# Cross-attention of a four-layer block: products with the values in runs of eight units, with twelve buffers of exponentials

**Trace summary.** One profiled execution on the slowest core, in us unless ns is written; L12 is line 12 of the kernel. 1 busy time (PEld: TensorE's weight loads), 2 busy tenths in 40 slices (PEclk: granted clock), 3 DMA queues, 4 the chain that ended last, 5 costly groups with the idle time before them and its releaser, 6 DMA issues. The chain is left out here.

```text
span 2369.6 us, 36586 instructions
## 1 busy us (share of the span) xinstructions
PE 1683.9 (71%) x11760; PEld 959.4 (40%) x11760; DVE 1586.1 (67%) x6679; ACT 943.5 (40%) x1801; POOL 240.1 (10%) x227
## 2 busy tenths in 40 slices
PE   5866400592826888883199991599999999974885
PEld 3544200251715555553156671244343343333553
DVE  5699999899656888844611116566776777617984
ACT  1444432351003666651221211156666666642332
POOL 2000000000000000000600005000000000004653
PEclk9756555696867999995599995589999999997998
DMA  3111110243010000005234202821231221000000
GB/s 127 59 52 56 60 60 28 85 157 130 1 61 11 7 10 10 2 1 184 101 131 126 81 22 76 170 58 24 45 81 23 45 46 23 1 10 28 10 9 18
DMA packets 92870, 132.23 MB, mean 56 GB/s; under 512 B 11784, under 2 KB 69698, under 8 KB 91294
## 3 DMA queue, kind: packets, MB, share of 16 engines
q1 hardware_dynamic: 84468, 109.76, 16.6%
q10 hardware_dynamic: 5168, 12.85, 1.4%
q0 software_dynamic: 3072, 7.53, 1.0%
HBM read 87.57 MB, written 43.40 MB: 55 GB/s over the span
## 5 line engine op out<-in xcount | busy, mean ns | idle before, releaser
L1216 DVE CUSTOM_DVE_ANT_0 xam_junk<-xam_s,xa_mask_q 128x512 bf16<-128x512 f32 x512 | 339.3, 689 | 151.2 <-PE xam_s L1121 150.0
L1289 ACT ACTIVATE xam_exp<-xam_s 128x512 f32<-128x512 f32 x512 | 301.3, 598 | 184.1 <-PE xam_s L1155 171.9
L1121 PE MATMUL xam_s<-xa_kT,xa_qT 96*128 96x512 bf16 x512 | 200.6, 394 | 13.4 <-DVE xam_max L1216 12.9
L1152 PE MATMUL xam_s<-xa_qT,xa_kT 99*128 99x512 bf16 x512 | 197.3, 385 | 8.6 <-ACT xam_exp L1289 8.4
L1155 PE MATMUL xam_s<-xa_mask_k,identb 128*128 128x512 bf16 x512 | 195.8, 382 | 0.0
L450 DVE TENSOR_TENSOR_SCAN cost<-m,cost,dist_chunk 128x33 f32<-128x33 f32 x576 | 163.9, 284 | 0.2 <-issue 0.2
L368 PE MATMUL ps_d<-xnT,ctxT 128*32 128x112 f32 (+4 forms) x3168 | 104.4, 308 | 68.9 <-ACT x_sb L518 38.5
L1216 DVE CUSTOM_DVE_ANT_0 l0m_junk<-l0m_s,l_tri_q 128x128 bf16<-128x128 f32 (+3 forms) x256 | 118.6, 487 | 44.7 <-PE l0m_s L1121 42.0
L1168 PE MATMUL xam_o<-xam_exp,xa_vt 128*32 128x512 f32 x1024 | 137.2, 605 | 0.0
L368 PEld LDWEIGHTS ps_d<-xnT,ctxT 128*32 128x32 f32 x3168 | 92.9, 161 | 104.6 <-ACT x_sb L518 47.7
L817 PE MATMUL ps_e<-near,start_terms 128*128 128x512 f16 x66 | 19.7, 299 | 160.8 <-DMA lag<-c_lag 160.8
(11 more groups left out here) (327 smaller groups left out, 3532.1 us busy)
## 6 DMA issues: line engine op xcount, KB each, us to landing
exw_w<-L_ffn_W SPq DMA_DIRECT2D x16, 1024.0 KB, 7.8
xa_kT<-keys_d SPq DMA_DIRECT2D x96, 128.0 KB, 4.7
dist_chunk<-dist SPq DMA_DIRECT2D x36, 264.0 KB
values_d<-kv_values SPq DMA_DIRECT2D x16, 512.0 KB, 2.6
xa_mask<-mask_BxSxS_ik SPq DMA_DIRECT2D x4, 2048.0 KB, 11.8
xa_vt<-values_d SPq DMA_DIRECT2D x16, 512.0 KB, 6.7
keys_d<-kv_keys SPq DMA_DIRECT2D x16, 384.0 KB, 2.5
x_sb<-x SPq DMA_DIRECT2D x2, 2048.0 KB, 11.3
```

The source lines that it names most:

```text
L1121: nc.tensor.matmul(ps1[n % 2][:, 0:w], qT[0:STK, slot(g, h), qt * P:(qt + 1) * P], kT[0:STK, slot(g, h), f * 512:f * 512 + w], start=True, ...
L1152: nc.tensor.matmul(o[:, q0:512], kT[:, slot(g, h), kt * P:(kt + 1) * P], qT[:, slot(g, h), q0:512], start=True, stop=False)
L1216: nc.vector.tensor_tensor_reduce(junk[:, n % NJ, 0:w], ps1[n % 2][:, 0:w], heads.bias_q(g, qt, f), 1.0, NEG * 4, ALU.add, ALU.max, mx[:, g ...
L1289: nc.scalar.activation(ebuf[at % NE][:, q0:512], ps2[at % 2][:, q0:512], ACT.Exp).then_inc(exped, 1)
```

**Old kernel.**

- time, median of 3 runs: 2372.66 us (2372.41 to 2375.83)
- span of the profiled execution: 2369.6 us
- TensorE busy in the span: 1683.9 us (71%)
- VectorE busy: 1586.1 us (67%)
- ScalarE busy: 943.5 us (40%)
- cross-attention's 512 units, exponential (L1289): 301.3 us, 598 ns each
- the same, maximum (L1216): 339.3 us, 689 ns each
- the same, values (L1168), 1024 instructions: 137.2 us, 605 ns each

**Task.**

```python
q = split_heads(query @ Wq.T); k = split_heads(key @ Wk.T); v = split_heads(value @ Wv.T)   # 16 heads of 16
scores = jnp.einsum('bhqd,bhkd->bhqk', q, k) * 4.0
scores = jnp.where(mask[:, None] == 0, finfo.min, scores)
attn = softmax(scores.astype(float32), axis=-1)
ctx = jnp.einsum('bhqk,bhkd->bqhd', attn, v)
return ctx.reshape(4, 512, 256) @ Wo.T
```

**Change tried.** The loop that fires the products with the values waits for eight finished units instead of four, and the ring of exponentials has twelve buffers instead of eight. Both are now fields of the class of heads; the self-attention keeps four and eight, the cross-attention gets eight and twelve.

```diff
-        NE = 8
+        NE = heads.exps
         ebuf = [nm.sb(f"exp{i}", [P, 512]) for i in range(NE)]
@@ class SelfHeads
-    early, ahead, weighs = 8, 8, 4
+    early, ahead, weighs, exps = 8, 8, 4, 8
@@ class CrossHeads
-    early, ahead, weighs = 0, 7, 4
+    early, ahead, weighs, exps = 0, 7, 8, 12
```

**Forecast.** The prediction took TensorE to bound the cross-attention. Its terms, -12 + 1 + 4, were summed to about -8 us, giving 2365 us, range 2355 to 2376; faster by over 0.2% 0.57, within 0.2% 0.27, slower 0.16.

**After the run.** New time over old: 0.998, so close to no change.

| | before | after |
|---|---|---|
| median time | 2373.33 us (2369.57 to 2378.76, 18 runs) | 2368.45 us (2366.32 to 2371.84, 18 runs) |
| span of the profiled execution | 2369.6 us | 2365.0 us (its own time: 2366.84 us) |
| cross-attention, start of the first score product (L1152) to start of the last product with the values (L1168) | 560.2 us | 554.3 us |

The ratio is 0.998, with a 95% interval of 0.9973 to 0.9987: faster by 0.13 to 0.27%, or 3 to 6 us. By the trace the stage lost 5.9 us.

A forecast was written before the change was run, and what follows sets the result against it.

The forecast's parts named there:

- -12 + 1 + 4: Cross-attention sum in us: saved entries and exits, larger leftover group at the end, time given back; stated as about -8 us.
- The saving for a pair of runs: TensorE, 64 pairs: second four follow in the first four's pipeline, saving 0.14 to 0.24 us each, 9 to 15 us.
- The buffers carry the longer run: Ring of exponentials: four extra buffers carry it over the longer gap, so exponentials should not wait for a buffer.
- What is given back: ScalarE and VectorE lose pauses to catch up: 0.2 to 0.4 us in each of 16 steps, 3 to 6 us.
- the two copies of the turned maxima: ScalarE, two per step at 1.0 us each: now stand in one run, part of the 0.2 to 0.4 us per step.
- Two conversions in one run: Mask conversions in one run of eight: only one pause absorbs both, so the second costs up to 0.26 us more.
- The end: End of the cross-attention: one more group of four is left over, costing about +0.9 us.
- The way to the other side: Lost pause exposes maxima copies' chain to next step's first scores: 1.0 us in 16 steps, about 2380 us; slower 0.16.
- the clock: TensorE in the cross-attention: busy in 545 of about 560 us, taken to be at full clock.

**Why the prediction was right in direction and too large in size.**

The forecast was 8 us faster (2365 us); measured are 5 us (2373.33 to 2368.45 us, ratio 0.998, 3 to 6 us by its interval). The forecast's own terms, -12 + 1 + 4, make -7 us and not -8. The main cause of the gain is as it was put: TensorE bounds the cross-attention, and a run of eight units' products with the values spares it one entry and one exit, 0.23 us of the 2.18 that two runs of four take. That four more buffers did it is excluded: with twelve buffers and four in a row the kernel took 2372.29 us, ratio 1.0002.

- **The saving for a pair of runs**, put at 0.14 to 0.24 us, is 0.23 by the trace (1.95 us for eight against twice 1.09): 14.7 us for 64 pairs, at the upper end of the 9 to 15 that were allowed. The two pairs of a step that stand clear of other work gain 0.24 each. The second four do follow in the first four's pipeline.
- **The buffers carry the longer run**: so it is. With eight in a row and only eight buffers the kernel took 2378.00 us, ratio 1.0019, slower than before the change; exponentials then wait for buffers, and that costs 0.5 us in a plain step.
- **What is given back** is the mis-sized term. The prediction took 3 to 6 us, spread over all 16 steps, for work of the other engines that loses a pause. It is 8.8 us by the step lengths (14.7 saved less 5.9 seen), and it sits in few steps. Of the 16 steps, the five plain ones (no work on a mask) and two that convert a mask give back 0.2 us each, 1.4 in all. The six steps that turn a mask give back all they had saved, 5.7 us. The last two give back 2.3, and the first gains 0.5 more than its share.
- **In the mask steps** the prediction had the right place, the two copies of the turned maxima on ScalarE (1.0 us each), but left out that a mask copy of 1.0 us stands right ahead of them. Copies and exponentials make a chain on ScalarE without a gap, 5.3 us long before and after. The run of four that stood inside it was free, since TensorE would have waited there anyway; taking it out saved nothing. With that one mask turn ten units earlier, the six steps fell from 35.84 to 35.08 us and the kernel to 2363.56 us (ratio 0.9961, 0.9948 to 0.9974), while the same move with four in a row changed nothing (2371.89 us, ratio 1.0001).
- **Two conversions in one run**, feared to cost 0.26 us more for the second, cost 0.42 and 0.51 us, no more than the same two had cost in runs of four.
- **The end**, put at +0.9 us for a larger last run, costs 0.08 there: the last run of eight takes 1.93 us, and the last run of four took 1.85, for it waited for the last exponentials. Nor was it a cost of its own, since the run that is added at the end has left the first step. The last two steps lose elsewhere: they are 0.65 us longer each, where step 14 should have gained 0.92 and step 15 0.06. In these steps there are few or no scores for maxima left. Step 15 is paced by ScalarE, which idles 1.80 us at each run of eight. In step 14 VectorE, which normalises after unit 5 and no longer has a run of values there, holds TensorE up once, for 0.7 us, where it did not before; and the last pair of runs, beside the copies of the maxima, loses 0.73. These are read from the trace; no run tried the last steps by themselves.
- **The way to the other side**, the chain of copies exposed by 1.0 us in every step, was a real mechanism. In the six mask steps it came to 0.93 to 1.00 us each (the 0.92 saved, and 0.01 to 0.08 on top). In the plain steps it was smaller: the pair of runs beside the copies lost 0.11 us where the clear pairs gained 0.24, and 0.18 of that is TensorE's longer wait for ScalarE at the end of the step (0.57 us after 0.39).
- **The first step** gained 2.3 us. Its last three pairs gave 0.24 or 0.25 each; the other 1.6 us lie before unit 9. There one run of four (1.09 us) has moved on to the next step, TensorE's clock left its lower level 2.9 us earlier in the stage (worth 1.45 us at half speed, an estimate), and VectorE held TensorE up by 0.92 us that were not there before. So the clock, which the prediction took to be full in the whole stage, has a part in the first step alone, an estimated 0.5 us of the 5.9 when that wait is taken off. Why it rose earlier is not shown.

**What to carry to other kernels.**

Joining short runs of column-tiled products saves an entry and an exit each time, and that is read from the trace in one line: the start of the next full product less that of the first tiled one, for the short and for the long run. But count the saving only where the engine has nothing to wait for: a run that stands inside another engine's chain is free, and taking it out turns it into a wait. Before joining runs, list what the other engines do between them, and move their longest jobs to just ahead of a run that stays.

**What the runs showed of the hardware.**

- A product with the values is two instructions, each on 32 columns. In the records of the trace the instructions of the four heads start 6 to 8 ns apart, and the next four 0.43 us later; after the last four it takes 0.55 us, thus 0.12 more, until a product on the full array starts (0.41 where the turn of the maxima follows, on 3 columns), and going in costs 0.09. These two together, with 0.02 us of stagger, are the 0.23 us. The Trainium skill's "TensorE: Matmul & The Clock Gate" (Measured speedup vs the span model) has tiles on different parts of the array run at the same time with some 4 ns of issue for each; the trace agrees in kind, with 6 to 8 ns. The price of changing between tiled and full products, which the saving here consists of, is from the trace alone.
- The stage begins with TensorE's clock at the lower of its two levels (0.50, or 1.2 GHz), where score products start 0.43 us apart; at the upper one it is 0.22. In the profiles of the three kernels with four in a row the clock rose 9.9 to 10.1 us into the stage, in those of the three with eight in a row 7.1 to 7.9 us. From the start of the stage to the rise TensorE was busy in 10.01 of 10.01 us before, and in 6.89 of 7.11 after, where one record is missing. The first run of values comes later than the rise in all six (10.6 and 13.6 us into the stage), so no run of values can have brought it about; what did is open.
- The steps repeat to 0.01 or 0.02 us from one profile to another, on kernels that share that part of the program (the first step to 0.08, one mask step to 0.05), while whole runs of one kernel scatter by 5 to 12 us. A difference of 0.03% that these timed runs could not resolve (a plain step's 0.72 us) is plain in the step lengths.
